# Folding the softmax sums on GpSimd, and moving low parts between VectorE and GpSimd, in a transformer block

### Which function is being tuned?

```python
def lora_linear(x, W, b, Bm, Am):            # RANK 16, SCALING 0.5
    return x @ W.T + b + SCALING * ((x @ Bm.T) @ Am.T)

def attn(x):                                 # DIM 512, 16 heads of 32
    q, k, v = (split_heads(lora_linear(x, ...)) for each of q, k, v)
    p = softmax(einsum('bhqd,bhkd->bhqk', q, k) * SCALE)
    return lora_linear(merge_heads(einsum('bhqk,bhkd->bhqd', p, v)), Wo, bo, Bo, Ao)

def ffn(x):                                  # 512 -> 2048 -> 512
    h = silu(x @ w_gate) * (x @ w_up)
    return keep_two_largest_of_four(h) @ w_down

x = x + attn(layernorm(x))
x = x + ffn(layernorm(x))
```

### Which lines change?

VectorE still adds the two halves of a group. For groups 0 to 2 GpSimd then adds the two tiles of queries-by-keys that are left in `p_sum` into the first of them, and signals `folded`. TensorE makes the group's sums from that one tile, four matmuls of the program in place of eight, all in the odd batch. GpSimd also makes the low parts of pieces 2 and 3 of the second gate and up block, which VectorE made after the additions of group 0. The low part `oT_lo` of group 0 moves from behind `normalise_o(0)` to between the two additions of group 2, and that of group 1 from behind `normalise_o(1)` to behind `p_fold`.

```diff
-        added = sem("added")
+        added, folded = sem("added"), sem("folded")
...
-            def sums(g, i):
-
-                if i == 0:
-                    pe.wait_ge(added, 2 * (g + 1))
+            def sums(g):
+
+                pe.wait_ge(folded, g + 1)
                 for j in range(GH):
                     mm = nc.tensor.matmul(ps_o[g % 2][j * HD:(j + 1) * HD, Q:2 * Q], ones[:, 0:HD],
-                                          p_sum[g % 2][:, j, i * Q:(i + 1) * Q], start=i == 0, stop=i == KH - 1)
-                if i == KH - 1:
-                    mm.then_inc(sum_ready, 1)
+                                          p_sum[g % 2][:, j, 0:Q], start=True, stop=True)
+                mm.then_inc(sum_ready, 1)
...
             for b in range(2, BATCHES_OF_SCORES):
                 scores(b)
                 weigh(b - 1)
-                sums(b // 2 - 1, b % 2)
+                if b % 2:
+                    sums(b // 2 - 1)
...
             for p in GU_PIECES[2:]:
                 lo_part(0, p)
-            for p in GU_PIECES[0:2]:
+            for p in GU_PIECES:
                 lo_part(1, p)
+            for g in range(G - 1):
+
+                pool.wait_ge(added, 2 * (g + 1))
+                nc.gpsimd.tensor_tensor(p_sum[g % 2][:, :, 0:Q], p_sum[g % 2][:, :, 0:Q], p_sum[g % 2][:, :, Q:KH * Q], ALU.add)\
+                    .then_inc(folded, 1)
             for t in range(QT):
                 inverse_deviation(TT + t)
...
             for g in range(G - 1):
                 add_probs(g, 0)
+                if g >= 2:
+                    oT_lo_part(g - 2)
                 add_probs(g, 1)
                 if g:
                     normalise_o(g - 1)
-                    oT_lo_part(g - 1)
                 else:
                     weight_o_lo(1)
-                    for p in GU_PIECES[2:]:
-                        lo_part(1, p)
...
             nc.vector.tensor_tensor(p_fold[:], probs[:, b % RING, :, 0:Q], probs[:, b % RING, :, Q:KH * Q], ALU.add)\
                 .then_inc(added, 1)
+            oT_lo_part(G - 3)
             normalise_o(G - 2)
```

### What does the profiler show before the change?

One profiled execution on the slowest core, in us unless ns is written; L12 is line 12 of the kernel. 1 busy time (PEld: TensorE's weight loads), 2 busy tenths in 40 slices (PEclk: granted clock), 3 DMA queues, 4 the chain that ended last, 5 costly groups with the idle time before them and its releaser, 6 DMA issues.

```text
span 156.6 us, 2861 instructions; the slowest of 8 cores (154.8 to 156.6 us)
## 1 busy us (share of the span) xinstructions
PE 149.4 (95%) x1177; PEld 118.0 (75%) x1177; DVE 117.5 (75%) x165; ACT 81.4 (52%) x111; POOL 43.0 (27%) x38
## 2 busy tenths in 40 slices
PE   7967999999999999999999999999999999999993
PEld 2446986776677676565566888999899999988892
DVE  0496969998972769778877489888888989689522
ACT  0388844745478976878301497826683540530200
POOL 5146958699999900000001000000000000000000
DMA  4999999900293003930049800680700000000003
GB/s 108 215 219 380 356 282 302 280 25 0 50 332 158 2 4 69 326 144 4 0 113 365 324 5 0 197 342 1 268 0 4 0 0 0 4 2 0 0 0 134
DMA packets 6076, 19.65 MB, mean 125 GB/s; under 512 B 816, under 2 KB 1072, under 8 KB 5808
## 3 DMA queue, kind: packets, MB, share of 16 engines
q1 hardware_dynamic: 5440, 18.48, 36.5%
q10 hardware_dynamic: 624, 0.99, 2.5%
HBM read 18.95 MB, written 0.52 MB: 124 GB/s over the span
## 4 chain that ended last, share of the span: by engine, by line
PE 81%; DVE 8%; DMA 7%; POOL 1%; issue 1%; ACT 1%; ACTq 1%; POOLq 0%
PE quad L638 8%; DMA b_raw<-lora_b_in 7%; DVE neg_max L984 6%; PE bank L461 4%; PE quad L642 4%; PE bank L297 3%; PE bank L298 3%; PE bank L299 3%; PE quad L391 3%; PE quad L445 2%; PE quad L621 2%; PE last L621 2%; PE bank L621 2%; PE last L619 2%; PE quad L619 2%; PE bank L619 2%
## 5 line engine op out<-in xcount | busy, mean ns | idle before, releaser
L984 DVE TENSOR_REDUCE neg_max<-quad 128x4 f32<-128x2048 f32 x8 | 18.3, 2293 | 2.3 <-PE quad L391 2.1
L752 ACT ACTIVATE gu_hi<-gu_raw 128x1024 fp32r<-128x1024 f32 x16 | 16.3, 1051 | 0.0
L719 POOL TENSOR_TENSOR gu_lo<-gu_raw,gu_hi 128x1024 fp32r<-128x1024 f32 x6 | 14.2, 2383 | 0.0
L691 POOL TENSOR_TENSOR rstd<-var_eps,neg_half 128x1 f32<-128x1 f32 x6 | 3.4, 571 | 36.5 <-DVE var_eps L953 36.5
L695 POOL TENSOR_TENSOR wqk_lo<-wqk_raw,wqk_hi 128x512 fp32r<-128x512 f32 x8 | 12.3, 1570 | 2.2 <-ACT wqk_hi L752 2.1
L1001 DVE TENSOR_TENSOR gu_lo<-gu_raw,gu_hi 128x1024 fp32r<-128x1024 f32 x10 | 11.9, 1221 | 0.5 <-ACT gu_hi L752 0.5
L816 ACT ACTIVATE probs<-quad 128x1024 f32<-128x1024 f32 x11 | 10.9, 1023 | 1.8 <-PE quad L445 1.2
L638 PE MATMUL quad<-dn_lo,hT_hi 128*128 128x512 f32 x28 | 10.9, 390 | 0.0
L638 PE MATMUL quad<-dn_hi,hT_hi 128*128 128x512 f32 x28 | 10.9, 390 | 0.0
L904 ACT ACTIVATE h_abs<-h 128x512 f32<-128x512 f32 x6 | 3.8, 633 | 12.8 <-DVE h L1143 12.8
L506 PE MATMUL last<-warm 128*128 128x512 bf16 x29 | 9.3, 470 | 1.0 <-POOL warm L678 1.0
(11 more groups left out here) (212 smaller groups left out, 431.8 us busy)
## 6 DMA issues: line engine op xcount, KB each, us to landing
gu_raw<-w_gu_in SPq DMA_DIRECT2D x16, 512.0 KB, 8.2
dn_raw<-w_down_in SPq DMA_DIRECT2D x8, 512.0 KB, 6.7
wqk_raw<-w_qk_in SPq DMA_DIRECT2D x3, 512.0 KB, 12.5
wv_raw<-w_v_in SPq DMA_DIRECT2D x1, 1024.0 KB, 15.3
wo_raw<-w_o_in SPq DMA_DIRECT2D x1, 1024.0 KB, 21.3
x_other<-x_in ACTq DMA_DIRECT2D x2, 256.0 KB, 6.0
y<-x_in SPq DMA_DIRECT2D x2, 256.0 KB, 5.7
wqk_raw<-w_qk_in SPq DMA_DIRECT2D x2, 256.0 KB, 10.4
```

The lines of the kernel that those rows point to most:

```text
L719: nc.gpsimd.tensor_tensor(piece(WLO, s, p), piece(RAW, s, p), piece(WHI, s, p).bitcast(F32), ALU.subtract).then_inc(lo_done[s, *p], 1)
L752: return nc.scalar.activation(dst, src, ACT.Copy)
L984: nc.vector.tensor_reduce(neg_max[:, g, t, 0:P:HD], quad[:], AX.X, ALU.max, negate=True)\
```

### What were the times without the change?

| | us |
|---|---|
| time, median of 3 (lowest, highest) | 158.85 (158.74, 159.28) |
| profiled execution, its own time | 158.42 |
| its span in the profile, slowest core | 156.6 |
| TensorE busy (share of the span) | 149.4 (95%) |
| VectorE busy | 117.5 (75%) |
| ScalarE busy | 81.4 (52%) |
| GpSimd busy | 43.0 (27%) |

### Did it help?

The edit cost 2.9% of the run time.

| | before | after |
|---|---|---|
| time, median of 6 (lowest, highest), us | 158.51 (157.92, 159.28) | 163.22 (162.87, 163.36) |
| ratio, with its 95% interval | | 1.0294 (1.0268 to 1.0320) |
| profiled execution, its own time / its span, us | 158.42 / 156.6 | 162.87 / 160.7 |
| GpSimd busy, us | 43.0 | 57.7 |
| VectorE busy, us | 117.5 | 121.2 |

A forecast was written before the change was run, and what follows sets the result against it. TensorE full, but in groups 1 and 2 the loop exponential, two additions, normalisation, oT_hi, next exponential binds. Terms -0.3 + 0.5 + about 0.2 of contention give +0.4 us: 159.3 us expected, range 157.7 to 160.8.

The forecast's parts named there:

- the meeting of the third fold with p_fold: End of the attention: GpSimd's fold of group 2 slows VectorE's p_fold, delaying it by perhaps 0.7 us.
- the low parts could push the fold of group 0 past its use: Start of the attention: two extra low parts on GpSimd could make the first fold late; no size given.
- Contention: VectorE and GpSimd slowing each other in the attention, entered in the forecast's sum at about 0.2 us.
- The batch that follows the first exponential without sums ahead of it: Batch 3 of the attention: its scores start earlier without the sums ahead, gaining 0.3 us at best.
- The matmuls that the folds save TensorE: Sums of three groups: at most 1.3 us plus some 0.2 us at each of two waits; little reaches the end.
- The low part oT_lo between the two additions of group 2: VectorE in the binding loop of the attention: the moved 0.48 us instruction adds about +0.5 us.
- these two terms: In the attention: -0.3 us from batch 3 without sums ahead, +0.5 us from oT_lo between group 2's additions.
- The strongest way to the other side: Attention: exponentials follow TensorE at once, folds are always ready, most of 1.7 us returns: 157.4 us; faster overall 0.27.
- the later exponentials wait behind oT_hi: ScalarE in the attention: later exponentials queue behind oT_hi, which itself waits 2.4 us for o_norm.

### Why was the prediction wrong: the low parts were left out of its sum?

**The main cause.** GpSimd's two extra low parts (passes of 2.37 us each when nothing disturbs them) run in the same microseconds as VectorE's additions of group 0, and the two engines keep each other out. The additions took 5.37 us in place of 2.36 us, the first fold began 5.4 us after the additions' start, where 2.4 us would have done, and lasted 3.25 us in place of 2.37 us; TensorE stood for 2.39 us. Then its clock ran at the lower of its two levels for several microseconds. The additions were held up like this on seven of the eight cores; on the eighth it was VectorE's subtraction ahead of them, which took 7.00 us, and TensorE stood for 2.72 us. With the low parts moved alone, no fold in the kernel, the additions took 5.40 us and the kernel 1.0% longer. With the whole change kept but the low parts made after the attention, the attention took 22.05 us against 21.99 us before and 25.5 to 26.9 us in the changed kernel.

**What was foreseen.** The forecast was 159.3 us, a small loss; measured were 163.22 us, outside its range of 157.7 to 160.8 us. It had read the mechanism from one row: a VectorE subtraction beside GpSimd's low parts took 2.25 us against 1.22 us alone. The Trainium skill, page "SBUF — State Buffer", section "Who interferes with whom", states the rule behind this row: a VectorE instruction with two inputs in SBUF contends with a GpSimd instruction that reads SBUF. The section "SBUF: two separate sides" of the same page of the Trainium skill says that whichever starts first has the shared ports for the whole instruction, and the other is blocked. The trace of the slowest core is near that rule: the last 1.0 us of one pass of GpSimd, the 2.4 us of another and 2 x 1.2 us of additions make 5.8 us, and the additions took 5.37 us.

**The step that failed.** The forecast used the row for the wrong instructions. It priced the meeting of the third fold with p_fold (0.7 us, measured 2.08 - 1.22 = 0.86 us; with it, and without the low parts, the attention was 0.06 us longer than before), and named in one sentence that the low parts could push the fold of group 0 past its use, without a price. That sentence was the result. The trace of the kernel before gave a lower bound for it. GpSimd is not idle when the attention begins: it makes earlier low parts until 54.62 us, where the first scores start at 48 us. Two more passes of 2.37 us take it to 59.4 us, and the two additions, begun at 57.02 us, fall into that time. If nothing overlaps, the second pass and the additions are through at 61.7 us, whichever goes first, and a fold of 2.4 us takes the sums to 64.1 us. TensorE came to them at 63.6 us, and would come at 63.2 us without the sums of the batch before: a wait of 0.5 to 0.9 us. Measured were 2.39 us. Counted from the copy of the last tile of v, the additions ended another 0.65 us later, and the fold itself met VectorE's next subtraction and took 0.9 us more. Nor was there a gain to set against this: in the kernel before VectorE stood for 0.92 us behind the two low parts, so that taking them away freed nothing that anything waited for. Contention was entered at 0.2 us; it was 3.5 to 4.8 us with what it set off (25.5 to 26.9 us against 22.05 us).

**The clock was not in the sum.** A TensorE that had 95% of the span before was taken to keep its speed. After the wait the sums took 1.08 us in place of 0.43 us, and the weighted values 1.86 us in place of 1.00 us. With ten matmuls whose results nothing uses filling the wait, and the fold just as late, the clock stayed at 1.00 and the kernel took 160.67 us against 158.05 us of the kernel before beside it: the loss fell from 4.7 us to 2.6 us, so nearly half of it was the clock's.

**What held.** The batch that follows the first exponential without sums ahead of it was given 0.3 us at best; the folds without low parts and with oT_lo in its old place won 0.34 us of the attention, and 0.24 us of it show at that batch (its exponentials began 3.51 us after the copy of the last tile of v, 3.75 us in the kernel before). The matmuls that the folds save TensorE, put at up to 1.7 us with the waits, indeed did not come back as time: in that run TensorE's weight loads waited 2.6 us for exponentials (1.6 us in the kernel before) and its matmuls 0.6 us for normalised outputs. The low part oT_lo between the two additions of group 2 was given 0.48 us; it cost 0.40 us (22.05 against 21.65 us). Together these two terms came to +0.06 us, where the forecast had +0.2 us. The strongest way to the other side, most of 1.7 us won, did not come near. One reading was off without entering the sum: the forecast has the later exponentials wait behind oT_hi, which stands 2.4 us for o_norm, but 1.40 us of that come after the last exponential (at 76.75 us) and could delay none.

### What carries over to other kernels?

When work moves between VectorE and GpSimd, lay both queues side by side for the stretch where it lands, and add up, not overlap, the instructions of both that read SBUF twice; then see who waits for the last of them. An engine that was idle is not free if its instructions keep another out: three spots were tried for these low parts on GpSimd, and all three met an instruction of VectorE that TensorE was waiting for. And where a wait of 2.4 us opens in a stretch that TensorE had filled, the price is the wait and the slower microseconds behind it, here nearly as much again.

### What did the runs show of the hardware that was not expected?

- A blocked engine need not be next. On one core of the changed kernel a subtraction of VectorE, begun at 53.46 us, ended only after three passes of GpSimd that followed each other without a gap (until 59.38 us) and kept their usual 2.38 us each; it took 7.00 us for 1.2 us of work. The same was seen on one core with the low parts moved alone (7.01 us) and on one with the wait filled (7.04 us). The rows of the changed kernel:

```profile
53.46 7.00 DVE L1011 TENSOR_TENSOR wo_lo<-wo_raw,wo_hi 128x1024 fp32r<-128x1024 f32 x1 [0.71 <-ACT wo_hi L756]
...
52.24 7.14 POOL L718 TENSOR_TENSOR gu_lo<-gu_raw,gu_hi 128x1024 fp32r<-128x1024 f32 x3
```

- An instruction with one tile as its input is not safe either. The normalisation from SBUF to SBUF, with its two factors by row, took 2.59 us beside GpSimd's low part and 0.55 us alone. The section "Who interferes with whom" of the page "SBUF — State Buffer" of the Trainium skill names this kind, `tensor_scalar`, among those that can take the shared pair of ports when their operands meet certain conditions; the trace agrees. The instruction o_norm, with one of its two inputs in PSUM, was not held up beside the second fold (0.42 us before and after).
- After nearly the same wait (2.39 us on the slowest core, 2.42 to 2.72 us on the others) the low clock cost two cores about 2.6 us and the other six about 1.3 us (the stretch against that with the wait filled), so that cores with the same work left the attention that much later. Why it differed from core to core is not shown.
